# Moving the x scales to the end of a step, and TensorE's conv and LoRA issue points, in a fused conv and linear layer

**Profile.** How to read it: one execution, slowest core, us unless ns; L and a number is a source line. 1 busy time by engine, 2 the same in 40 slices (tenths; PEclk the granted TensorE clock), 3 DMA queues, 4 the chain that set the end, 5 groups by cost and what they waited for, 6 DMA issues and landing times.

```text
span 1820.9 us, 23406 instructions
## 1 busy us (share of the span) xinstructions
PE 1637.9 (90%) x8808; PEld 819.6 (45%) x8808; DVE 1197.6 (66%) x2101; ACT 373.1 (20%) x480; POOL 43.3 (2%) x86
## 2 busy tenths in 40 slices
PE   8598988888988888988889988889888889888899
PEld 5244444444544444544444444445444445444454
DVE  5698776766676766666766766656767666667661
ACT  3462221211221211211121211111212112111110
POOL 1211000000000000000000000000000000000000
PEclk9799999999999999999999999999999999999999
DMA  5911111110111110111111111111111101111111
GB/s 228 292 48 70 47 70 47 69 66 36 59 69 46 69 67 36 58 69 46 69 58 35 69 46 69 69 36 56 69 46 69 61 33 67 63 53 69 49 38 52
DMA packets 28101, 121.56 MB, mean 67 GB/s; under 512 B 3632, under 2 KB 5936, under 8 KB 22960
## 3 DMA queue, kind: packets, MB, share of 16 engines
q1 hardware_dynamic: 27504, 120.12, 18.5%
q10 hardware_dynamic: 576, 1.16, 0.2%
HBM read 87.11 MB, written 34.16 MB: 67 GB/s over the span
## 4 chain that ended last, share of the span: by engine, by line
issue 86%; PE 5%; DVE 4%; POOL 1%; ACT 1%; DMA 1%; POOLq 1%; DVEq 0%; ACTq 0%
PE out_ps L959 2%; PE out_ps L965 2%; PE out_ps L961 2%; DVE wst L640 1%; DMA bst<-in_lb 1%; ACT wst L458 1%; POOL amax L388 1%; DVE bsel L668 1%; POOLq L387 0%; DVE amax L545 0%; PE conv_ps L939 0%; DVE xsp L588 0%; DVE yy_mem L596 0%; DVE yy_mem L604 0%; DVE yy_mem L607 0%
## 5 line engine op out<-in xcount | busy, mean ns | idle before, releaser
L959 PE MATMUL out_ps<-wst,yt_mem 128*128 128x512 f16 x1984 | 609.3, 389 | 137.4 <-DVE yt_mem L615 135.8
L961 PE MATMUL out_ps<-wst,yt_mem 128*128 128x512 f16 x1984 | 606.8, 388 | 0.0
L965 PE MATMUL out_ps<-wst,yt_mem 128*128 128x512 f16 x1984 | 602.5, 386 | 0.0
L961 PEld LDWEIGHTS out_ps<-wst,yt_mem 128*128 128x128 f16 x1984 | 197.1, 99 | 250.4 <-issue 26.9
L959 PEld LDWEIGHTS out_ps<-wst,yt_mem 128*128 128x128 f16 x1984 | 160.8, 98 | 303.7 <-DVE wst L656 144.0
L604 DVE SCALAR_TENSOR_TENSOR yy_mem<-yy_mem,yb 128x256 f32<-128x256 f32 x240 | 105.5, 481 | 214.1 <-ACT yy_mem L413 214.1
L965 PEld LDWEIGHTS out_ps<-wst,yt_mem 128*128 128x128 f16 x1984 | 160.4, 98 | 181.4 <-issue 10.3
L588 DVE SCALAR_TENSOR_TENSOR xsp<-yy_mem,scl,xsp 128x1024 f16<-128x1024 f32 x120 | 154.0, 1283 | 74.2 <-ACT xsp L406 74.2
L406 ACT ACTIVATE xsp<-yy_mem,scl 128x1024 f16<-128x1024 f32 x120 | 137.8, 1149 | 296.1 <-DVE yy_mem L584 296.1
L413 ACT ACTIVATE yy_mem<-conv_ps,es 128x512 f32<-128x512 f32 x120 | 82.4, 687 | 527.2 <-PE conv_ps L939 525.9
L939 PE MATMUL conv_ps<-xsp,g_sp 128*128 128x256 f16 x1440 | 177.1, 273 | 10.1 <-DVE xsp L588 6.1
(11 more groups left out here) (96 smaller groups left out, 857.2 us busy)
## 6 DMA issues: line engine op xcount, KB each, us to landing
xq<-in_xq SPq DMA_DIRECT2D x32, 1026.5 KB, 4.9
wst<-in_xr SPq DMA_DIRECT2D x62, 512.0 KB, 3.7
out<-wst SPq DMA_DIRECT2D x62, 512.0 KB, 2.6
wst<-in_wt SPq DMA_DIRECT2D x8, 2048.0 KB, 15.8
bst<-b_parts_scratch SPq DMA_DIRECT2D x18, 64.0 KB, 8.9
yy_mem<-in_xr SPq DMA_DIRECT2D x2, 512.0 KB, 4.4
out<-yy_mem SPq DMA_DIRECT2D x2, 512.0 KB, 2.6
xsp<-in_g SPq DMA_DIRECT2D x1, 768.0 KB, 5.4
```

Of the source, the lines that this page charges most:

```text
L959: nc.tensor.matmul(out_ps[:, c, :], yh, w_part(c, k, 0), start=(k == 0), stop=False)
L961: nc.tensor.matmul(out_ps[:, c, :], yh, w_part(c, k, 1), start=False, stop=False)
L965: nc.tensor.matmul(out_ps[:, c, :], yl, w_part(c, k, 0), start=False, stop=False)
```

**Old kernel.**

| | before |
|---|---|
| time, median of 3 runs | 1834.08 us |
| span of the profiled execution | 1820.9 us |
| PE (TensorE) busy | 1637.9 us, 90% |
| DVE (VectorE) busy | 1197.6 us, 66% |
| ACT (ScalarE) busy | 373.1 us, 20% |
| POOL (GpSimd) busy | 43.3 us, 2% |
| mean granted TensorE clock | 0.959 |

**Reference program.**

```python
def cond(x, c, weight, c_weight, bias):
    out = lax.conv_general_dilated(x, weight, (1,), [(4, 4)],
              dimension_numbers=('NCH', 'OIH', 'NCH'), feature_group_count=4)
    return out + jnp.einsum('nd,od->no', c, c_weight)[:, :, None] + bias[None, :, None]

def ffn(x, weight, bias, lora_A, lora_B, starts):       # x (32, 128, 2048)
    y = jnp.einsum('bsd,od->bso', x, weight) + bias
    seg = jnp.searchsorted(starts, jnp.arange(B), side='right') - 1
    a = jnp.clip(seg - 1, 0, 2)
    lo = jnp.einsum('bsr,bor->bso', jnp.einsum('bsd,brd->bsr', x, lora_A[a]), lora_B[a])
    return y + jnp.where((seg > 0)[:, None, None], lo, 0)

return x + ffn(cond(x, cond_128, L0_cond_weight, L0_cond_c_weight, fside_S_0), ...)
```

**Modification.** The call of `x_scales` for image n+2 moves on VectorE from behind `x_max` to behind the last `low_y`, just ahead of `combine_x` of image n+2. On TensorE the conv groups go from behind tiles 7, 15, 20, 26 to behind tiles 5, 12, 18, 24, the transpose from behind tile 23 to 22, and the first LoRA pair from behind tile 28 to 27. The first step keeps its order.

```diff
                 if ahead and not first:
                     x_max(n + 2, par)
-                    x_scales(n + 2, par, n + X_PMAX)
                 if more:
                     conv_out(n + 1, nxt, 3)
                 chunk_out(n, par, 0)
@@
                     low_y(n + 1, nxt, 3, first)
                 if first:
                     x_max(n + 2, par)
+                if ahead:
                     x_scales(n + 2, par, n + X_PMAX)
-                if ahead:
                     combine_x(n + 2, 0)
                     low_x(n + 2, par, 0)
@@
-                convs, t_at, lora_at = ([15, 20, 24, 27], 25, 30) if first else ([7, 15, 20, 26], 23, 28)
+                convs, t_at, lora_at = ([15, 20, 24, 27], 25, 30) if first else ([5, 12, 18, 24], 22, 27)
```

**After the run.** The kernel now needs 10.7% less time.

| | before | after |
|---|---|---|
| time, median | 1833.99 us (4 runs) | 1638.31 us (1637.19 to 1638.97, 4 runs) |
| span of the profiled execution | 1820.9 us | 1635.4 us |
| PE busy | 1637.9 us, 90% | 1584.1 us, 97% |
| DVE busy | 1197.6 us, 66% | 1205.7 us, 74% |
| mean granted TensorE clock | 0.959 | 0.992 |

The time after is 0.8932 of the time before (95% interval 0.8918 to 0.8945): 195.7 us less, where 177 us less were forecast.

The account below looks back on a forecast made before the run. TensorE was taken to bound the steady loop, standing still at each step's head. Removing 28 waits of 4.87 us and restarts of 1.48 us saves 178 us: 1834 - 178 = 1656, predicted as 1657 us, between 1646 and 1680.

Parts of the forecast that it names:

- The wait should vanish: Head of each steady step: 10.5 us freed on VectorE's path against 4.87 needed, so TensorE's wait and slow restart go.
- The issue points leave every producer in time: TensorE's steady loop: earlier conv and LoRA positions delay no producer, by the busy times of the same step.
- The scales meet a finished all-reduce: VectorE behind low_y: the moved x scales find GpSimd's all-reduce done; only ScalarE's next high half, with slack, follows.
- The rival way to end slower: First conv group, two tiles earlier, meets unfinished x each step; TensorE waits some 7 us, time 1852 us; no chance given.
- The sum, 28 x (4.87 + 1.48) = 178 us: TensorE's 28 step heads: 4.87 us late start plus 1.48 us slow restart saved each, taken from 1834 us.
- a new wait: Milder slower case in TensorE's loop: a new 1 us wait per step, giving about 1684 us; no chance given.

**Why the prediction was wrong in size and right in cause.**

The main cause of the outcome: VectorE no longer stands 6.72 us a step behind GpSimd's all-reduce, which the scales of x wait for, while the last conv group lies ready. With the x scales moved and nothing else, the kernel took 1635.13 us against 1828.49 us for the kernel before on the same chip, 0.8937 of before, the same as with the full change (0.8932). Each of 28 steps of the loop won the wait of TensorE at its head and the slow restart behind it, in which TensorE's first tiles ran at half the clock.

**The wait should vanish: right.** The prediction held that 7.92 us taken out of VectorE's path, and 2.6 us from the earlier conv group, would cover the 4.87 us wait. After the change the low half of the linear layer's input for the next step ends 3.5 us before TensorE asks for it, 2.1 us with the scales moved alone, and TensorE's line of 28 waits (135.8 us) is gone. The end of that low half moved by 8.3 us against TensorE's work, not by 10.5: it was 4.74 us behind the end of the last LoRA pair's issue (948.24 against 943.50 us) and is now 3.52 us ahead. VectorE now waits 1.08 us for ScalarE ahead of conv_out, and 1.07 us ahead of the chunk outputs, for TensorE's first LoRA pair.

**The issue points leave every producer in time: right in the steady steps, wrong in the first step of the loop.** Moved alone they took the kernel to 1717.36 us. They bring the third conv group, and the maximum and the all-reduce behind it, two tiles earlier, so each wait halves (63.2 us in 28). Once the scales stand elsewhere, that path ends early anyway, and they add nothing. In the first step of the loop they cost: the first conv group, now two tiles earlier, waits 6.39 us for the low half of x, where it waited 3.59 us before and 3.79 us with the scales moved alone. That step takes 57.20 us, and 54.02 us with the scales moved alone. The timeline of TensorE before and after:

```profile
189.47 2.00 PE L939 MATMUL conv_ps<-xsp,g_sp 128*128 128x256 f16 x12 [3.59 <-DVE xsp L588]
```

```profile
189.92 2.74 PE L938 MATMUL conv_ps<-xsp,g_sp 128*128 128x256 f16 x12 [6.39 <-DVE xsp L588]
```

**The scales meet a finished all-reduce: nearly.** In the steady step read here VectorE still waits 0.39 us for it. The low half of x that follows ends at 960.53 (959.25 + 1.28), and the first conv group needs it 6 tiles after 958.51, at 966.6, so it costs nothing; over the 28 steps it ends at least 5.7 us ahead. The rival way to end slower, that the first conv group would wait for x in each step, occurred in the first step of the loop alone, and there by the issue points: with them moved alone the wait was 6.47 us.

```profile
959.25 1.28 DVE L588 SCALAR_TENSOR_TENSOR xsp<-yy_mem,scl,xsp 128x1024 f16<-128x1024 f32 x1 [1.31 <-ACT xsp L406]
```

That is the timeline of VectorE after the change.

**The sum, 28 x (4.87 + 1.48) = 178 us: both terms too small, and this is the first of two steps that failed.** They were read from one step, the one at 948.37. Over all 28 steps of the same trace, the gaps (start of a step less the end of issue of the last LoRA pair, its row's start + 0.43) sum to 140.4 us, 5.01 each. The restarts (first three tiles less 3 x 1.35) sum to 48.6 us, 1.74 each, and run from 1.28 to 2.91 us. Together that is 189.0 us, 11.2 more than the sum had. The two spans differ by 185.5: nearly all of the rest is the first step of the loop, which apart from its wait at the end took 53.81 us before and takes 57.20. An expensive restart in the timeline of TensorE before:

```profile
781.71 1.03 PE L959 MATMUL out_ps<-wst,yt_mem 128*128 128x512 f16 x2 [4.96 <-DVE yt_mem L615]
784.35 1.01 PE L959 MATMUL out_ps<-wst,yt_mem 128*128 128x512 f16 x2
786.96 0.90 PE L959 MATMUL out_ps<-wst,yt_mem 128*128 128x512 f16 x2
788.61 0.59 PE L959 MATMUL out_ps<-wst,yt_mem 128*128 128x512 f16 x2
```

Here the first two tiles take 2.64 and 2.61 us and the third 1.65, 2.85 us more than three at 1.35. That the price is the clock's and not the wait's was measured by itself: with 4.3 us of useless matmuls in each wait, the step began as late as ever, the granted clock stayed at 1.00, and the kernel took 1777.61 us, 50.9 less. That is against the 1828.49 us of the kernel before on the same chip, and there the whole closes: 50.9 us for the restarts and the other 142.5 us (1777.61 less 1635.13, the time with the scales moved alone) for the waits, 193.4 us in all; the trace's 48.6 and 140.4 are each a little under. The Trainium skill, TensorE: Matmul & The Clock Gate, section HAM oscillation — how this bites in real kernels, describes a kernel that waits about 3 to 5 us in every pass of its loop and pays the return to full clock in each; the trace agrees with 28 slow restarts for 28 waits. The same page of the Trainium skill, section What's actually happening, says that the number of slow matmuls varies from run to run; the traces agree, with 48.6 and 49.8 us of restarts in two executions of the kernel before, single ones of 1.27 to 2.92 us.

**A trace's gain was taken from another execution's time, and this is the second step that failed.** The 178 us come from an execution of span 1820.9 us and were subtracted from 1834 us. Time and span of one execution lie 1.8 us apart (1826.82 and 1825.0 before, 1637.19 and 1635.4 after), so the traced execution was about 11 us faster than the median. After the change the executions agree: 1637.2 to 1639.0. From 1820.9 + 1.8 = 1822.7 us the 189.0 us of all its steps, less the 3.4 us that the first step of the loop lost, lead to 1637.1 us, 1.2 us from the measured time; from 1834 us they lead to 1648.4. The forecast of 1657 us was 18.7 us above the measured time: the two terms hold 11.2 us of that and the starting point 11.4, and the unforeseen cost in the first step takes 3.4 back, which leaves 0.5 us open.

What the missing 9 to 11 us of the timed executions were is shown in part only. On another chip a second traced execution of the kernel before had a span 4.1 us longer: 1.1 us of it were restarts, 1.4 us gaps, and 1.6 us lay ahead of the first of the 28 waits. Of the 23 timed executions there, the three with spans of 1825.0 to 1825.2 us had a mean granted clock of 0.956 to 0.957, and the six above 1829.5 us one of 0.952 or 0.953, which points to more time at the lower clock in the slower ones. No trace was taken of an execution near 1834 us, so this stays open.

So the wait was sized from one step at the low end of its spread (4.87, in 4.83 to 5.22 us), the restart from one below the mean of a wide one, and the start was taken from other executions than the traced one. The range reached down to 1646, for it had room for a new wait but little for a larger gain.

**What to carry to other kernels.**

An engine that runs in program order should issue the consumer of a slow cross-engine result behind everything on the critical path that is ready, even if the producer stays where it is: here one moved call was worth 10.6%. A recurring TensorE wait of the length seen here costs that length and the restart. Size both over all their occurrences, not one; filling the wait with useless matmuls prices the restart by itself. If the profiled execution lies below the timed ones, start the sum from its own time as well, and let the range hold both. An issue point that is moved earlier and is in time in a steady step can still be too early in the first one (here 3.2 us, once).

**What the runs showed of the hardware.**

The granted clock also falls behind waits half as long as the 5 us of this kernel, but not behind each. With the issue points alone moved, so that TensorE stood still for 2.2 to 2.7 us between the end of issue and the next step, 7 of 28 restarts were slow, 1.4 to 1.7 us each; six of them ran their first two tiles at a granted clock of 0.50 to 0.56 (1.2 GHz for all or most of that stretch), and the seventh ran its first tile at 0.70. They did not follow the longest waits: behind the longest, 2.73 us, the restart was at full pace, and behind the shortest, 2.22 us, it was slow. In this stretch of that kernel the clock is 1.00 in the wait and 0.52 behind it (the eighth field, behind POOL's):

```profile
1051.50:1054.30 2.80, 0.50 (x3) 0.01 (x2) 2.77 (x6) 0.63 (x1) 0.00 (x0) 1.00 0.00 0
1054.30:1057.00 2.70, 2.70 (x9) 1.07 (x10) 1.39 (x4) 1.15 (x1) 0.00 (x0) 0.52 0.48 194
```

With 20 useless matmuls in each wait of the kernel before, gaps of 0.5 to 1.2 us by the same measure were left behind them, and none of 28 restarts was slow.
